# A recommender tower on one core: more one-hot rows on ScalarE, swapped banks, and a reordered last tile

**Profiler page.** One profiled execution on the slowest core, in us unless ns is written; L12 is line 12 of the kernel. 1 busy time (PEld: TensorE's weight loads), 2 busy tenths in 40 slices (PEclk: granted clock), 3 DMA queues, 4 the chain that ended last, 5 costly groups with the idle time before them and its releaser, 6 DMA issues.

```text
span 109.7 us, 3454 instructions
## 1 busy us (share of the span) xinstructions
PE 97.6 (89%) x1526; PEld 82.4 (75%) x1526; DVE 62.6 (57%) x120; ACT 54.3 (50%) x69; POOL 67.9 (62%) x72
## 2 busy tenths in 40 slices
PE   0569999999998997996999789998999989996992
PEld 0226888888887995995888579986889858994970
DVE  2099899899889999999920340302602072306130
ACT  3489006767786395399352199324771162121112
POOL 3788787877777777778677776777767710000000
PEclk9999999999999999999999999999999999999999
DMA  2999998888887895121212211122111210000000
GB/s 43 326 408 389 372 402 273 285 277 241 319 267 259 215 395 191 48 60 39 57 48 61 69 49 51 54 58 66 54 49 54 60 42 0 6 6 6 0 0 1
DMA packets 5321, 15.35 MB, mean 140 GB/s; under 512 B 1749, under 2 KB 1749, under 8 KB 5306
## 3 DMA queue, kind: packets, MB, share of 16 engines
q1 hardware_dynamic: 3170, 10.53, 27.2%
q0 software_dynamic: 1984, 4.07, 12.7%
q10 hardware_dynamic: 152, 0.53, 1.4%
HBM read 15.12 MB, written 0.00 MB: 138 GB/s over the span
## 4 chain that ended last, share of the span: by engine, by line
PE 75%; DVE 13%; ACT 4%; DMA 4%; issue 1%; SPq 0%
PE mlp_ps L315 17%; PE look_ps L315 17%; PE mlp_ps L392 11%; PE gram_ps L378 9%; DVE low L497 8%; PE look_ps L406 8%; PE turn_ps L357 5%; DMA table<-tab_dram 4%; PE mlp_ps L366 4%; DVE onehot L484 3%; ACT high L565 2%; PE look_ps L414 2%; ACT vecs L588 1%; PE gram_ps L386 1%; DVE dots L505 1%
## 5 line engine op out<-in xcount | busy, mean ns | idle before, releaser
L282 POOL DMA_INDIRECT rows<-tbl_dram,ids_rows x62 | 66.9, 1078 | 19.5 <-issue 18.3
L484 DVE TENSOR_SCALAR onehot<-ids_wide,row_ids 128x768 fp32r<-128x768 int32 (+2 forms) x50 | 33.4, 710 | 5.3 <-ACT ids_wide L559 2.5
L315 PE MATMUL look_ps<-onehot,high 128*128 128x512 f32 (+1 forms) x52 | 16.2, 420 | 1.7 <-ACT high L565 0.8
L588 ACT COPY vecs<-turn_ps 128x512 f32<-128x512 f32 (+1 forms) x16 | 9.8, 619 | 14.2 <-PE turn_ps L357 14.2
L505 DVE STREAM_TRANSPOSE dots<-gram_ps 128x864 f32<-128x864 f32 x4 | 4.3, 1083 | 21.4 <-PE gram_ps L378 15.8
L315 PE MATMUL mlp_ps<-onehot,high 128*128 128x384 f32 (+1 forms) x56 | 15.0, 369 | 1.3 <-DVE onehot L484 1.3
L497 DVE TENSOR_TENSOR low<-table,high 128x1024 fp32r<-128x1024 f32 (+1 forms) x12 | 15.7, 1349 | 0.0
L315 PEld LDWEIGHTS look_ps<-onehot,high 128*128 128x128 f32 x52 | 10.3, 210 | 5.0 <-DVE onehot L484 3.1
L315 PE MATMUL mlp_ps<-onehot,low 128*128 128x384 f32 (+1 forms) x56 | 14.0, 353 | 0.0
L315 PE MATMUL look_ps<-onehot,low 128*128 128x512 f32 (+1 forms) x52 | 13.9, 376 | 0.0
L565 ACT CAST high<-table 128x1024 fp32r<-128x1024 f32 (+1 forms) x12 | 13.3, 1155 | 0.9 <-DMA table<-tab_dram 0.9
(11 more groups left out here) (40 smaller groups left out, 66.7 us busy)
## 6 DMA issues: line engine op xcount, KB each, us to landing
table<-tab_dram SPq DMA_DIRECT2D x6, 640.0 KB, 6.0
table<-tab_dram SPq DMA_DIRECT2D x5, 512.0 KB, 6.2
ids_wide<-ids_onehot_dram SPq DMA_DIRECT2D x4, 512.0 KB, 5.3
rows<-tbl_dram,ids_rows POOLq DMA_INDIRECT x62, 3.1
w_sb<-w_dram SPq DMA_DIRECT2D x1, 768.0 KB, 8.0
table<-tab_dram ACTq DMA_DIRECT2D x1, 512.0 KB, 5.1
w_sb<-w_dram SPq DMA_DIRECT2D x1, 512.0 KB, 9.1
known<-xt_dram SPq DMA_DIRECT2D x1, 256.0 KB, 8.0
```

The source lines that it names most:

```text
L282: nc.gpsimd.indirect_dma_start(rows[:, place, :], None, tables[field], bass.IndirectOffsetOnAxis(ap=ids_rows[:, at:at + 1], axis=0)).then_ ...
L315: return nc.tensor.matmul(look_banks(c)[:, f, samples(c)], part(2 * c + f)[:, k, :], onehot[:, (CHUNK0[c] + k) % RING, f, samples(c)], sta ...
L484: nc.vector.tensor_scalar(onehot[:, at % RING, 0:FIELDS_OF[c], samples(c)], wide_of(c), row_ids[:, (CHUNKS[c] - 8) // 2, k:k + 1], None, A ...
L588: copy(vecs[:, t % 2, :, KNOWN + g.start:KNOWN + g.stop], spread(turn_ps[:, (NFIRST + u) % 2, :], len(g))).then_inc(turn_saved, 1)
```

**Timings so far.**

| what | value |
|---|---|
| time, median of 3 | 111.73 us (111.13 to 112.56) |
| the profiled execution's own time | 111.49 us |
| its span in the profile | 109.7 us |
| granted TensorE clock, mean | 1.0 |
| TensorE matmul busy | 97.6 us (89%) |
| VectorE busy | 62.6 us (57%) |
| ScalarE busy | 54.3 us (50%) |
| GpSimd busy (gathers) | 67.9 us (62%) |
| chain of waits, by engine | PE 75%, DVE 13%, ACT 4%, DMA 4% |

**Computes.**

```python
e = jnp.stack([tbl_0[ids[:, 0]], ..., tbl_25[ids[:, 25]]], axis=1)   # 512 x 26 x 128
combined = jnp.concatenate([e, r_dense_x[:, None, :]], axis=1)       # 512 x 27 x 128
interact = jnp.einsum('bfd,bgd->bfg', combined, combined)
z = interact[:, _TRIU_I, _TRIU_J]                                    # 512 x 351
h = jnp.concatenate([z, r_dense_x], axis=1)                          # 512 x 479
h = jnp.maximum(h @ W_top1 + b_top1, 0.0)                            # 512
h = jnp.maximum(h @ W_top2 + b_top2, 0.0)                            # 256
y = h @ W_top3
```

**Change tried.** Five more one-hot rows are made by ScalarE (two in couple 0, one more in couple 3, two in couple 5), so that VectorE makes five fewer; the distances of couple 5 go to `dots` instead of a PSUM bank. Even couples accumulate in `mlp_ps` and odd ones in `look_ps`, the reverse of before. The dense part of layer 1 for tile 0 runs after the fifth chunk of couple 5 instead of behind that couple. In the last but one tile, the last tile's fourth turn stands in the middle of layer 1 and its first product behind it, with the other products placed between the parts of layer 2.

```diff
--- before.py
+++ after.py
@@ -49,7 +49,7 @@
 
 SPREAD = 2
 
-ACT_COUPLES = [1, 2, 3, 4]
+ACT_ROWS = {0: [5, 6], 1: [7], 2: [7], 3: [8, 9], 4: [9], 5: [8, 9]}
 
 
 FIRST_GROUPS = [range(0, 4), range(4, 6)]
@@ -99,17 +99,12 @@
 
 
 def by_act(c, k):
-    return c in ACT_COUPLES and k == CHUNKS[c] - 1
-
-
-def dve_rows(c, k):
-
-    return sum(not by_act(a, b) for a in range(c + 1) for b in range(CHUNKS[a] if a < c else k + 1))
-
-
-def act_rows(c):
-
-    return sum(a <= c for a in ACT_COUPLES)
+    return k in ACT_ROWS.get(c, [])
+
+
+def rows_made(c, k, act):
+
+    return sum(by_act(a, b) == act for a in range(c + 1) for b in range(CHUNKS[a] if a < c else k + 1))
 
 
 def row_place(t, i):
@@ -132,7 +127,7 @@
         pick = sb("pick", [2 * SPREAD, 2 * SPREAD], F32R)
         row_ids = sb("row_ids", [P, 2, MAX_CHUNKS])
         ids_rows = sb("ids_rows", [P, NL + TILES * NG], I32)
-        row_ids_neg = sb("row_ids_neg", [P, 2])
+        row_ids_neg = sb("row_ids_neg", [P, 2, MAX_CHUNKS])
         ids_in = sb("ids_in", [2 * SPREAD, BATCH], I32)
         ids_flat = sb("ids_flat", [2 * SPREAD, BATCH], F32R)
         ids_wide = sb("ids_wide", [P, WIDE, 2, BATCH])
@@ -207,7 +202,7 @@
             return slice(0 if c < EARLY_COUPLES else P, BATCH)
 
         def look_banks(c):
-            return look_ps if c % 2 == 0 else mlp_ps
+            return mlp_ps if c % 2 == 0 else look_ps
 
         def pairs_bank(c):
 
@@ -239,9 +234,8 @@
             def wide_dma(c):
                 if c >= WIDE:
 
-                    sp.wait_ge(onehot_ready[0], dve_rows(c - WIDE, CHUNKS[c - WIDE] - 1))
-                    if c - WIDE in ACT_COUPLES:
-                        sp.wait_ge(onehot_ready[1], act_rows(c - WIDE))
+                    sp.wait_ge(onehot_ready[0], rows_made(c - WIDE, CHUNKS[c - WIDE] - 1, False))
+                    sp.wait_ge(onehot_ready[1], rows_made(c - WIDE, CHUNKS[c - WIDE] - 1, True))
                 n = FIELDS_OF[c] * BATCH
                 sp.dma_start(wide_int[:, c % WIDE, 0:FIELDS_OF[c], :].rearrange("p f b -> p (f b)"),
                              ids_onehot[2 * c * BATCH:2 * c * BATCH + n].rearrange("(o n) -> o n", o=1)
@@ -275,7 +269,7 @@
                                allow_small_or_imprecise_dtypes=True).then_inc(consts_ready, 1)
 
             for i, n in enumerate((8, 10)):
-                nc.gpsimd.iota(row_ids_neg[:, i:i + 1], pattern=[[1, 1]], base=1 - n, channel_multiplier=-n,
+                nc.gpsimd.iota(row_ids_neg[:, i, 0:n], pattern=[[-1, n]], base=0, channel_multiplier=-n,
                                allow_small_or_imprecise_dtypes=True).then_inc(neg_ready, 1)
 
             def gather(field, at, place, landed):
@@ -317,9 +311,9 @@
 
             def row_made(c, k):
                 if by_act(c, k):
-                    pe.wait_ge(onehot_ready[1], act_rows(c))
+                    pe.wait_ge(onehot_ready[1], rows_made(c, k, True))
                 else:
-                    pe.wait_ge(onehot_ready[0], dve_rows(c, k))
+                    pe.wait_ge(onehot_ready[0], rows_made(c, k, False))
 
             def look_up(c, between={}):
                 n = CHUNKS[c]
@@ -362,6 +356,11 @@
                 return rows[:, row_place(t, i), :]
 
             def dense(t, ns):
+                if t == 0:
+
+                    pe.wait_ge(look_saved, COUPLES - 1)
+                    pe.wait_ge(x_landed, 16)
+                    pe.wait_ge(wx_landed, 16)
                 for n in ns:
                     nc.tensor.matmul(mlp_ps[:, n // N1_DVE, h_cols[n % N1_DVE]], w1_sb[:, PAIR_CHUNKS, n * P:(n + 1) * P],
                                      known[:, DENSE, bass.ts(t, P)], start=(n % N1_DVE == 0), stop=False,
@@ -382,6 +381,8 @@
 
             def turn_pairs(t):
                 for c in range(PAIR_CHUNKS):
+                    if t == 0 and c == 2:
+                        pe.wait_ge(look_saved, COUPLES)
                     pe.wait_ge(pairs_packed, t * PAIR_CHUNKS + (c + 1))
                     nc.tensor.transpose(pairs_bank(c), pairs[:, c * P:(c + 1) * P], ident[:]).then_inc(pairs_turned, 1)
 
@@ -433,14 +434,11 @@
             between = {k: [lambda part=part: gram(0, part)] for part, k in enumerate(GRAM_AFTER)}
             between[0] = [lambda: turn(1, 0)]
             between[2] = [lambda: turn(1, 1)]
+            between[4] = [lambda: dense(0, range(N1))]
             look_up(5, between)
-            pe.wait_ge(look_saved, COUPLES)
-            pe.wait_ge(x_landed, 16)
-            pe.wait_ge(wx_landed, 16)
             pe.wait_ge(w1_landed, 16)
             pe.wait_ge(w2_landed, 16)
             pe.wait_ge(small_landed, 16)
-            dense(0, range(N1))
             sums = [(c, n) for c in range(PAIR_CHUNKS) for n in range(N1)]
             for t in range(TILES):
                 last = t == TILES - 1
@@ -449,12 +447,26 @@
                     layer3(t - 1)
                 if not last:
                     turn(t + 1, 2)
+                if t + 2 < TILES:
                     turn(t + 1, 3)
                 turn_pairs(t)
                 if last:
                     layer1(t, sums)
                     layer2(t, range(N1))
                     layer3(t)
+                elif t + 2 == TILES:
+
+                    layer1(t, sums[:6])
+                    turn(t + 1, 3)
+                    layer1(t, sums[6:])
+                    gram(t + 1, 0)
+                    pe.wait_ge(y_saved, t)
+                    layer2(t, range(0, 2))
+                    gram(t + 1, 1)
+                    layer2(t, range(2, N1))
+                    gram(t + 1, 2)
+                    dense(t + 1, range(N1))
+                    gram(t + 1, 3)
                 else:
                     layer1(t, sums[:6])
                     pe.wait_ge(pairs_saved[2], t + 1)
@@ -464,13 +476,11 @@
                     if t > 0:
                         pe.wait_ge(y_saved, t)
                     layer2(t, range(0, 3))
-                    if t + 2 < TILES:
-                        turn(t + 2, 0)
+                    turn(t + 2, 0)
                     gram(t + 1, 2)
                     layer2(t, range(3, N1))
                     dense(t + 1, range(N1))
-                    if t + 2 < TILES:
-                        turn(t + 2, 1)
+                    turn(t + 2, 1)
                     gram(t + 1, 3)
 
         @block.vector
@@ -597,21 +607,29 @@
                 act.wait_ge(y_done, t + 1)
                 copy(y[:, bass.ts(t, P)], look_ps[0:1, 0, P:2 * P]).then_inc(y_saved, 1)
 
-            def make_row(c):
-                k = CHUNKS[c] - 1
-                at = CHUNK0[c] + k
+            def make_rows(c):
                 if c < SPREAD:
-                    act.wait_ge(wide_ready, c + 1)
+                    act.wait_ge(wide_ready, SPREAD)
                 else:
                     act.wait_ge(wide_landed[c - SPREAD], 16)
-
-                nc.scalar.activation(gram_ps[:, :, samples(c)], wide_of(c), ACT.Abs,
-                                     bias=row_ids_neg[:, (CHUNKS[c] - 8) // 2:(CHUNKS[c] - 8) // 2 + 1]
-                                     ).then_inc(dist_ready, 1)
-                act.wait_ge(dist_ready, act_rows(c))
-                act.wait_ge(chunk_done, at - RING + 1)
-                nc.scalar.activation(onehot[:, at % RING, :, samples(c)], gram_ps[:, :, samples(c)], ACT.Relu,
-                                     bias=1.0, scale=-1.0).then_inc(onehot_ready[1], 1)
+                n = samples(c).stop - samples(c).start
+                if c < COUPLES - 1:
+                    dist = gram_ps[:, :, samples(c)]
+                else:
+                    dist = dots[:].rearrange("p g q -> p (g q)")[:, 0:2 * n].rearrange("p (f b) -> p f b", f=2)
+                for k in ACT_ROWS[c]:
+                    at = CHUNK0[c] + k
+                    if rows_made(c, k, True) > 1:
+
+                        act.wait_ge(onehot_ready[1], rows_made(c, k, True) - 1)
+
+                    nc.scalar.activation(dist, wide_of(c), ACT.Abs,
+                                         bias=row_ids_neg[:, (CHUNKS[c] - 8) // 2, k:k + 1]).then_inc(dist_ready, 1)
+                    act.wait_ge(dist_ready, rows_made(c, k, True))
+                    if at >= RING:
+                        act.wait_ge(chunk_done, at - RING + 1)
+                    nc.scalar.activation(onehot[:, at % RING, :, samples(c)], dist, ACT.Relu,
+                                         bias=1.0, scale=-1.0).then_inc(onehot_ready[1], 1)
 
             def save_last_layer1():
                 t = TILES - 1
@@ -628,27 +646,28 @@
             make_high(0)
             make_high(1)
             save_wide(1)
+            act.wait_ge(neg_ready, 2)
+            make_rows(0)
             make_high(2)
             make_high(3)
             save_look_up(0)
-            act.wait_ge(neg_ready, 2)
-            make_row(1)
+            make_rows(1)
             make_high(4)
             make_high(5)
             save_first(0)
             save_look_up(1)
```

(7 more changed lines are left out.)

**After the run.** Slower: a run takes 1.3% more time than it did.

| | before | changed |
|---|---|---|
| median of 4 executions | 111.5 us (111.13 to 112.56) | 112.99 us (112.61 to 113.48) |
| ratio | | 1.0127 (95%: 1.0076 to 1.0177) |
| profiled execution, span | 111.49, 109.7 us | 112.61, 110.8 us |
| its granted TensorE clock, mean | 1.0 | 0.999 |
| median in a second set | 111.95 us (22 executions) | 112.58 us (12, 110.45 to 113.45) |

The change made the kernel slower, by 1.5 us in the first set and by 0.6 us in the second. The ratios of this text leave out executions more than 1.5% above a kernel's fastest; in the second set one execution of 110.45 us makes that leave out most of the others (ratio 0.9982, 0.9928 to 1.0036), so its medians stand beside it.

A forecast was written before the change was run, and what follows sets the result against it. TensorE was taken to bound the kernel. Terms: +0.5 (couple 3's row) - 0.6 (dense part) - 0.2 (last tile's order) = -0.3 us, so 111.4 us, range 110.0 to 112.7.

The forecast's parts named there:

- ScalarE's second one-hot row in couple 3: Couples 3 and 4: last row ends about 1.05 us later, conversions and VectorE's differences start later, TensorE's gap grows: +0.5 us.
- the last tile's new order merely reorders a full TensorE: Last tile: its later turn and product only reorder a full TensorE, at most -0.3 us, -0.2 in the sum.
- the dense part inside the last look-up: Behind couple 5: the 0.89 us wait goes, layer 1 starts near 65.3 instead of 65.69: -0.4 to -0.9 us.
- the slower case: Couple 5: ScalarE falls behind, so couple 3's last row and tile 1's products wait as well: about 113 us.
- two rows more in the first couple gain nothing: First couples: nothing gained, since VectorE's same first four rows and differences and ScalarE's two rows come before TensorE wants them.

**Why the prediction was wrong.**

The prediction was 111.4 us (110.0 to 112.7); 112.99 us was measured, against 111.5 us before. The measured loss has one steady cause, a second one-hot row on ScalarE that delays the look-ups by 0.5 us, and one changing cause, a wait of TensorE for its own instructions behind the last tile's products, which lost 0.5 us in the profiled execution and nothing in another. The gain that was to outweigh them, 0.6 us from the dense part of layer 1, did not come.

- **Steady: ScalarE's second one-hot row in couple 3 (a couple is two looked-up fields), +0.5 us.** The prediction said that this row would end when TensorE wants it, hold back ScalarE's two conversions of the next tables to `high`, and so lengthen TensorE's wait in couple 4 by 0.5 us. VectorE did wait 0.43 us for the conversion. Couple 4 took 8.59 us instead of 8.26, and couple 3 8.23 instead of 7.98, since TensorE waited there for the row itself; from couple 1 to the fourth row of couple 5 it was 34.85 us instead of 34.28. The row put alone into the kernel before gives 34.79, taken out of the changed one 34.35. This term was right in size, and part of the wait stands one couple earlier than it said.
- **The step that failed: that the last tile's new order merely reorders a full TensorE, "at most -0.3 us" (-0.2 in the sum).** In the profiled execution the last tile took 0.8 us more. Of that, 0.51 us is layer 3 of the tile before, which stood still for 1.43 us behind the last product, where TensorE had waited 0.92 us for VectorE's pairs before. TensorE was short of instructions, not of data: the next 16 KB of instructions was called for only at 98.9 us, 2.7 us before layer 3 could go on, and the new order leaves TensorE 1.3 us of work from there to layer 3 (before: 2.5 us), above all the 64 short matmuls of the last product. With the old order put back the wait was gone, and the stretch from VectorE's last transposition to the last copy took 8.17 us instead of 8.69; the new order alone, in the kernel before, brought 1.32 us of wait and 0.46% of time (0.11 to 0.82); with 227 idle waits (on conditions long met) ahead of the look-ups' matmuls, which move the places where TensorE's instructions are cut into transfers, it went, and with 255, which bring the cut back to its place, it came again (1.10 us). Of the other 0.29 us, 0.20 is the last tile's third product, which paused inside; that fits a wait for the transfer before: with the cut moved by 227 instructions it took its usual 0.74 us, with the cut back in place 0.88 us. The last 0.09 us is within what kernels with the old order differ by.
- **That cost changes.** In a second profile of the changed kernel the transfer took 0.93 instead of 1.38 us, layer 3 waited 0.81 us, and VectorE's packing covered that: the last tile cost 0.1 us at most. The second set of times showed a loss of 0.6 us, not 1.5, which fits but is not shown to come from this. What makes a transfer short or long was not settled. Each put alone into the kernel before, the row and the order cost 0.3% (-0.1 to 0.7) and 0.5% (0.1 to 0.8); their sum, 0.8%, lies between the two sets, 1.3% and 0.6%.
- **Mis-sized: the dense part inside the last look-up, predicted -0.4 to -0.9 us (-0.6 in the sum), measured -0.23 us at layer 1 and then given back.** The prediction's own working, layer 1 at 65.3 us instead of 65.69, gives only -0.4. The 0.89 us wait went, but the dense part's own time moved the end of that look-up, and so ScalarE's copies for the next tile, later. Tile 1's first product, which before began 1.14 us after those copies, now begins right behind them: 67.54 us, against 67.22 before plus the 0.38 us carried from the look-ups, a net gain of 0.06 us. Alone, the dense part and the banks gave a ratio of 0.999 (0.996 to 1.002). The prediction named ScalarE's falling behind only for the slower case and stopped its sum at layer 1, one step before that wait.
- **Right: two rows more in the first couple gain nothing** (alone 0.9993, 0.9964 to 1.0022). Nor did taking the last couple's two rows out of a version without the two losses change the time (ratio to before 0.9993 without them, 1.0007 with them).
- The sum of the first profile, from couple 1 on: +0.57 (couple 3), -0.06 (dense part, to tile 1's first product), 0 in tiles 1 and 2, +0.29 and +0.51 (last tile) = +1.31 us; the first look-up was 0.2 us earlier, and the span grew by 1.1 us. The start itself differs by up to 1 us between executions, which is why no single time separates the parts.

**What to carry to other kernels.**

Moving work off a waiting engine pays only if the wait it fills is the one that work now stands in: the dense part behind a chunk of the last look-up gave nothing, the same work in a 1.04 us wait for a one-hot row made the kernel 0.7% faster (ratio 0.9933, 0.9896 to 0.9969) in nine of 12 executions. In the other three the mean granted clock was 0.984 or 0.985 and the time 112.5 to 112.9 us, more than before; in the profile of a version with one copy more cut in two, TensorE outran the gathers, waited 1.28 us for rows, and ran on at a granted clock of 0.50 for some 3 us. Follow an expected gain past the first instruction that starts earlier to the next place where two engines meet. And where hundreds of very short instructions follow each other, look at when the transfers of TensorE's instructions start before calling a reordering free.

**What the runs showed that was not expected.**

- After an instruction transfer ended, layer 3 went on 1.2 to 1.5 us later in all five profiles in which it waited: 98.9 + 1.38 us, then 101.63; in the second profile 99.3 + 0.93 us, then 101.54.
- Idle waits in TensorE's queue are free only up to a point. 1.8 of them per matmul (227 over 128 matmuls) left couple 1, with matmuls of 512 samples, at 7.96 us, but made couple 3, with 384, take 9.38 instead of 8.23; 3.8 per matmul (226 over 60) made couple 1 take 13.18 us.
- Some products of 64 matmuls took 0.94 to 0.97 us instead of 0.74. Which ones differed between kernels. Moving the cut by 227 instructions left six of the changed kernel's seven as they were, and the cause of these was not found; the seventh is the last tile's third, which went back to 0.74 us.
